# The first layer's own-list gathers wait for the weighted sum four tiles back instead of five

## What was changed

In the loop over the tiles, GpSimd's own gathers of tile t wait until `s_pv` has reached t - 3 (the weighted sum of tile t - 4 is done) instead of t - 4 (the weighted sum of tile t - 5). The wait begins with tile 4 instead of 5. The five buffers and all else stay as they are.

```diff
                 for t in range(T - 1):
-                    if t >= GR:
-                        pool.wait_ge(s_pv, t - GR + 1)
+                    if t >= GR - 1:
+                        pool.wait_ge(s_pv, t - GR + 2)
                     gather_own(t, 0, K, s_g[0][t % GR])
                     gather_shared(t)
```

## What the kernel has to compute

```python
# first layer (cosine attention), KEEP_RATIO = 0.5
h = jnp.maximum(_layernorm(x, axis=-1), 0.0)
Qn = _cos_normalize(h @ Wq.T)
Kn = _cos_normalize(h @ Wk.T)
att = jnp.where(adj > 0, Kn @ Qn.T, NEG)
att = jax.nn.softmax(att, axis=1)
prop = att @ h                      # rows without a neighbour keep h
x = x + (1.0 - KEEP_RATIO) * prop + KEEP_RATIO * h
# second layer (additive attention)
h = jnp.maximum(_layernorm(x, axis=-1), 0.0)
g = h @ W.T + b_W
e = (g @ a1)[:, None] + (g @ a2)[None, :] + b_a[0]
e = jnp.where(e > 0, e, 0.2 * e)
att = jax.nn.softmax(jnp.where(adj > 0, e, NEG_INF), axis=1)
x = x + att @ g
```

## Baseline

| what | value |
|---|---|
| time, median of 3 | 1604.84 us (1604.47 to 1605.89) |
| profiled execution: time / span | 1603.53 us / 1601.4 us |
| GpSimd (POOL) busy | 1105.1 us, 69% |
| TensorE (PE) busy | 1072.3 us, 67% |
| VectorE (DVE) busy | 1049.8 us, 66% |
| ScalarE (ACT) busy | 965.3 us, 60% |
| adjacency loads, 256 of 1 MB | 16.9 us each from issue to landing |
| DMA share of the span's first 20 slices of 40 | 9 tenths or more |
| DMA share of the last 20 slices | 2 tenths |

### Profiler output for the unedited kernel

One profiled execution on the slowest core, in us unless ns is written; L12 is line 12 of the kernel. 1 busy time (PEld: TensorE's weight loads), 2 busy tenths in 40 slices (PEclk: granted clock), 3 DMA queues, 4 the chain that ended last, 5 costly groups with the idle time before them and its releaser, 6 DMA issues.

```text
span 1601.4 us, 21638 instructions
## 1 busy us (share of the span) xinstructions
PE 1072.3 (67%) x5729; PEld 812.2 (51%) x5729; DVE 1049.8 (66%) x4249; ACT 965.3 (60%) x2795; POOL 1105.1 (69%) x1121
## 2 busy tenths in 40 slices
PE   6977778788777878778766255455556555555556
PEld 4653555555555556555556144354445444444445
DVE  6995688878887978887776245445445445545445
ACT  5663867797787868877678554454444454444433
POOL 2247777677677767766674577777777777777774
PEclk9997889899999989989887577877777777777677
DMA  9999999999999999999922222222222222222222
GB/s 360 420 390 392 388 399 400 394 370 394 401 368 387 400 400 366 399 399 402 390 73 46 47 56 58 57 58 57 59 59 57 57 59 59 57 58 57 57 59 44
DMA packets 90472, 358.43 MB, mean 224 GB/s; under 512 B 23653, under 2 KB 36328, under 8 KB 57576
## 3 DMA queue, kind: packets, MB, share of 16 engines
q1 hardware_dynamic: 49128, 277.05, 43.6%
q0 software_dynamic: 34304, 71.42, 17.7%
q10 hardware_dynamic: 6912, 8.52, 1.5%
HBM read 344.18 MB, written 12.72 MB: 223 GB/s over the span
## 4 chain that ended last, share of the span: by engine, by line
POOL 38%; DMA 25%; issue 14%; PE 11%; DVE 7%; ACT 4%; SPq 0%; ACTq 0%; POOLq 0%; DVEq 0%
DMA arena<-in_adj_dram 21%; POOL arena L542 19%; POOL arena L537 12%; POOL arena L965 4%; PE ps L1027 4%; DMA arena<-tab,idx_shared 4%; POOL arena L973 3%; PE ps L1050 2%; ACT prod L1215 1%; PE ps L1062 1%; PE ps L580 1%; PE ps L1064 1%; DMA tab<-arena 1%; PE ps L1008 1%; DVE norm L1379 1%
## 5 line engine op out<-in xcount | busy, mean ns | idle before, releaser
L965 POOL DMA_INDIRECT arena<-tab,idx_own x320 | 324.0, 1012 | 132.0 <-issue 92.1
L542 POOL DMA_INDIRECT arena<-tab,idx_own x320 | 328.9, 1028 | 97.5 <-issue 97.5
L1027 PE MATMUL ps<-arena,fold 128*128 128x512 fp8e4 x1024 | 282.9, 411 | 98.1 <-DMA arena<-in_adj_dram 97.6
L557 PE MATMUL ps<-prod,column 128*128 128x384 f32 (+1 forms) x128 | 105.3, 923 | 315.3 <-DVE prod L633 315.3
L607 ACT ACTIVATE arena<-arena,negm 128x773 f32<-128x773 f32 (+1 forms) x64 | 58.5, 914 | 378.4 <-DVE negm L679 378.4
L973 POOL DMA_INDIRECT arena<-tab,idx_shared x216 | 209.5, 970 | 88.8 <-issue 56.9
L633 DVE TENSOR_TENSOR prod<-ident,arena 128x384 f32<-128x384 f32 (+3 forms) x70 | 39.5, 571 | 346.1 <-DMA arena<-tab,idx_shared 346.1
L537 POOL DMA_INDIRECT arena<-tab,idx_shared x216 | 204.0, 944 | 86.9 <-issue 63.7
L1027 PEld LDWEIGHTS ps<-arena,fold 128*128 128x128 bf16 x1024 | 91.3, 100 | 246.3 <-DMA arena<-in_adj_dram 141.2
L1215 ACT ACTIVATE prod<-prod,arena 128x128 f32<-128x128 f32 x528 | 203.4, 390 | 0.0
L557 PEld LDWEIGHTS ps<-prod,column 128*128 128x128 f32 x128 | 29.8, 289 | 330.3 <-issue 302.0
(11 more groups left out here) (200 smaller groups left out, 2376.7 us busy)
## 6 DMA issues: line engine op xcount, KB each, us to landing
arena<-in_adj_dram SPq DMA_DIRECT2D x256, 1024.0 KB, 16.9
arena<-tab,idx_own POOLq DMA_INDIRECT x640, 2.8
arena<-tab,idx_shared POOLq DMA_INDIRECT x432, 2.6
tab<-arena ACTq DMA_DIRECT2D x16, 260.0 KB, 7.4
tab<-tw ACTq DMA_DIRECT2D x32, 130.0 KB
res<-in_x_dram SPq DMA_DIRECT2D x8, 512.0 KB, 11.7
out_dram<-arena SPq DMA_DIRECT2D x64, 64.0 KB, 1.6
prod<-in_L_gnn_Wq_dram SPq DMA_DIRECT2D x1, 64.0 KB
```

Of the source, the lines that this page charges most:

```text
L542: pool.indirect_dma_start(out=GO[q][:, s, :], out_offset=None, in_=tab1, in_offset=bass.IndirectOffsetOnAxis(ap=idx_own[:, t, s:s + 1], ax ...
L557: last = nc.tensor.matmul(T_ps[t % 4][:, 0:n * P], column[:, 0:1].to_broadcast([P, P]), on_diag[t % 2][:, 0:n, :], start=True, stop=True)
L965: pool.indirect_dma_start(out=G[t % GR][:, s, :], out_offset=None, in_=tab0, in_offset=bass.IndirectOffsetOnAxis(ap=idx_own[:, t, s:s + 1] ...
L1027: last = nc.tensor.matmul(keys_ps[t % 2], fold[:, PIECE_BITS * f + b, :], ring8[m % RING][:, b * WORDS:(b + 1) * WORDS], start=False, stop ...
```

## Measured

The kernel now needs 13.1% more time.

The changed kernel takes 1814.04 us (median of 8, 1811.32 to 1819.97) against 1604.65 us of the kernel before in the same session: 1.131 times as long (95% interval 1.130 to 1.133), 209 us slower. The profiled execution has a span of 1815.7 us.

What follows compares the result with a forecast made beforehand. The prediction took a two-step loop through gathers, products, key bank and folds to bound the first layer: 13.1 us per tile, 1.4 more over 59 tiles, 83 us, giving 1690 us, with a range of 1640 to 1745.

Steps and rivals of the forecast that it cites:

- the sign: Whole kernel: the change makes it slower, chance 0.94; no difference 0.04, faster 0.02.
- The stream set the pace before, and GpSimd had little to spare: First layer before: adjacency stream paces tiles at about 11.7 us; GpSimd's gathers use 10.5 us, its weighted-sum waits total 32.5 us.
- One wait moved by a step closes a loop over two steps: First layer: GpSimd loses its step of lead; the loop spans two TensorE steps instead of three, 25 us or 12.5 per tile.
- Which path the loop takes: Weighted sum, gathers 9.3 us, products 6.3, extraction freeing the key bank 3.4, folds and next weighted sum about 6.
- 6.8 + 6 = 12.8: After the products: 3.4 us to free the key bank, 3.4 for a compaction, then folds and weighted sum about 6.
- A thinner stream lands the gathers earlier and gives some back: First layer: a less loaded stream lands gathers earlier, so 13.1 us per tile, against 12.5, or 14.2 with a compaction.
- The sum: First layer: 1.4 us more per tile over 59 tiles, 83 us.
- The second layer kept its time: Second layer: its time stays the same.
- The way to the other side: First layer: landing shrinks from about 5 to below 3 us, compaction falls into slack, loop fits 11.7 us; 1605 us stays.

## Looking back

### Why the prediction had the sign and a loop over two steps, and missed its path and its size

**The measured outcome and its main cause.** The change made the kernel 209 us slower, 1814.0 against 1604.7 us, where 1690 us, with a range of 1640 to 1745, had been forecast. GpSimd's gathers of a tile now start one step (one tile of every engine's fixed order) later, and this closes a loop over two steps that before ran over three: weighted sum; eight or nine gathers; products; compaction on VectorE, which packs the neighbours found for two later tiles into lists; TensorE's offset matmuls (L1035), which wait for the compaction; and behind them in TensorE's order the next weighted sum. In all, TensorE waited 257.7 us for the compaction, 27.3 us before. Waiting four back only for the tiles whose products precede a compaction, 26 of 59, made the kernel 1.130 times as long, as the whole change did (1.131). Moving the offset matmuls behind a weighted sum, with the wait four back everywhere, brought it down to 1722 us (1.078 times); the same move up to tile 43 in the kernel before changed nothing (0.9995). So TensorE's wait for the compaction is the longest path of the loop, and about 86 of the 209 us are gone without it; the other 122 stay with shorter paths over the same two steps, through the key bank (the PSUM bank into which TensorE folds a tile's adjacency, and which VectorE's extraction frees), the masks that ScalarE makes for TensorE's owners, and the PSUM bank of the weighted sum. No run tells their shares apart.

**The stream set the pace before, and GpSimd had little to spare: right.** From 300 to 700 us the kernel before moved 387 GB/s; the changed kernel moved 299 GB/s from 300 to 900. These are the rows of the two stretches (PE, PEld, DVE, ACT and POOL busy, then TensorE's granted clock, the DMA share and GB/s), first of the kernel before and then of the changed one:

```profile
300.00:700.00 400.00, 319.46 (x1865) 226.09 (x1866) 331.56 (x1607) 315.18 (x1082) 288.96 (x292) 0.93 1.00 387
```
```profile
300.00:900.00 600.00, 384.80 (x2106) 267.18 (x2104) 377.45 (x1817) 361.58 (x1249) 321.71 (x334) 0.81 0.81 299
```

The stream of adjacency pieces now waits for a free one of its six buffers, the ring, and the ring for TensorE's folds. The DMA share was 1.00 and is 0.81, and no engine is busy more than 384.80 of 600 us: nothing is the bottleneck but the loop. That GpSimd had little to spare shows in its wait for the weighted sum, which went from 32.5 to 284.2 us by one step less of lead. The Trainium skill, in "Perfetto Trace Analysis", section "Optimization Strategy", advises to find for each gap the semaphore that it waits on and the instruction that updates it. That is what was needed here, and a step further than the engine that waits most: GpSimd's 284.2 us of waiting name the weighted sum, and TensorE's 257.7 us name what made it late.

**One wait moved by a step closes a loop over two steps: right.** The second weighted sum after one at 494.21 us ended at 526.75, and the gathers that it released began at 527.02.

**Which path the loop takes: wrong, and the larger miss.** The prediction led the loop from VectorE's extraction through the key bank to the next folds, with the compaction counted only as 3.4 us that stand ahead of the extraction. It said 28.4 us for two tiles, 14.2 per tile. The compaction has a reader of its own. TensorE waits for it in the offset matmuls of the same step, before the second half of the folds, and TensorE's fixed order hangs all that follows on that wait. Measured: 4.4 us from the products to the compaction's result, and 12.1 us from there to the end of the next weighted sum, 16.5 together, where the prediction had 6.8 + 6 = 12.8. The whole round was 32.5 us, 16.3 per tile. TensorE waited for the key bank 12.5 us in all, and for the compaction 257.7. The loop that was forecast exists behind the other: with the offset matmuls moved out of the way everywhere, 55 weighted sums took 541 + 213 us, 13.7 us each, and the wait for the key bank was 93.5 us. That this is near the forecast 12.5 to 14.2 us doesn't prove the forecast loop, as the wait for the owners' masks was 120.3 us in the same run.

**In the last stretch the compaction's result comes still later.** From tile 44 on it comes behind the extraction and the decoding, so all three are in the loop. From the timelines of the changed kernel, TensorE's and then VectorE's rows of one round:

```profile
811.59 1.28 PE L1064 MATMUL ps<-arena,diag 128*128 128x130 f32 x10
...
837.70 0.56 PE L1035 MATMUL ps<-spill,below 128*128 128x2 f32 x2 [11.77 <-DVE spilled_to L1460]
...
843.62 1.28 PE L1064 MATMUL ps<-arena,diag 128*128 128x130 f32 x10
...
827.83 0.56 DVE L1511 TENSOR_TENSOR prod<-arena 128x384 f32<-128x384 f32 x1 [2.73 <-DMA arena<-tab,idx_shared]
```

The products start at 827.83 and the offsets at 837.70, 9.9 us later; from weighted sum to weighted sum (812.87 to 844.90) are 32.0 us for two tiles. The round is no longer than the 32.5 us of the earlier one, since less of TensorE's work stands behind the offsets here: 7.2 us from their start to the end of the next weighted sum. The prediction spoke of the compaction as something that stands ahead of the extraction in some steps and did not look at this stretch.

**A thinner stream lands the gathers earlier and gives some back: wrong for most of the layer.** The prediction took 13.1 us per tile where its loop gave 12.5, and 14.2 with a compaction, and counted on this. From the start of the last shared gather to the products were 6.3 us before (405.01 to 411.27) and 5.8 us after (504.50 to 510.27). Wherever the products waited for that gather, it took 5.98 us in the median before (33 times, 200 to 800 us) and 5.85 us after (31 times, 200 to 1000 us). The mean DMA share had fallen from 1.00 to 0.81, but the stream comes in bursts: whenever TensorE frees the ring, up to six pieces of 1 MB are under way. During 27 of the 31 gathers the share was 0.95 or more, as in the second of these rows of the changed kernel. The first shows one of the few that fell between two bursts; it landed in 2.6 us:

```profile
565.01:567.59 2.58, 2.58 (x12) 1.17 (x12) 0.00 (x0) 2.37 (x12) 0.94 (x1) 0.91 0.25 55
504.50:510.27 5.77, 0.00 (x0) 0.00 (x0) 0.90 (x2) 4.32 (x10) 4.55 (x5) 0.76 1.02 402
```

After the adjacency loads had ended it was 2.6 us as well:

```profile
1048.73 0.95 POOL L973 DMA_INDIRECT arena<-tab,idx_shared  x1 [0.30 <-issue]
...
1051.33 0.69 DVE L1511 TENSOR_TENSOR prod<-arena 128x512 f32<-128x512 f32 x1 [3.89 <-DMA arena<-tab,idx_shared]
```

So a gather does land earlier when the DMA engines have little else to do, but few gathers met such a moment. This is read from the traces; no run tested it alone. By the Trainium skill, "DMA: Bandwidth & Descriptors", section "Issuing engines are not separate DMA queues", DMAs issued from different engines run on the same 16 DMA engines and interleave; 5.8 us beside the stream and 2.6 without it agree.

**The sum.** The forecast was 1.4 us more per tile over 59 tiles, 83 us. Between the 4th and the 59th weighted sum the kernel before took 647 us and the changed kernel 846, 11.8 and 15.4 us per tile, 3.6 more. Of the step from 13.1 to 16.3 us in a full round, 1.1 are the giving back that didn't come (14.2 to 13.1) and 2.1 are the longer loop (28.4 to 32.5 us for two tiles), of which the way from the products through TensorE's wait is 3.7 of 4.1 us. The mean stays below 16.3 because many rounds are shorter (28 to 32 us for two tiles), and because in places the turns of 9 and 22 us are broken by steps of 13 to 17 us (14.8 and 17.4 in one). The second layer kept its time within 4 us, as forecast.

**The way to the other side** (landing below 3 us, the compaction in slack, 1605 us) failed on the same two points: the landing stayed at 5.8 us while the stream ran, and the compaction was not in slack, as TensorE waited for it 28 times.

### What to carry to other kernels

A wait that is met most of the time can still hold up a pipeline: in the trace it cost 32.5 us, and one step less of lead cost 209. Before a buffer's release is tightened by a step, walk the loop from the release back to itself through every engine's fixed order, count the steps that it spans, and divide the sum of its latencies by them; look for every semaphore that the late engine feeds, since the first reader in program order counts and not the one that seems to matter. When a loop is found, a second one may lie close behind it (here 13.7 us per tile behind 15.4), and then the removal of one wait gives back less than its rows show (86 us of 257.7).

### What the runs showed of the hardware beyond this

After the 10.8 us in which TensorE waited for the compaction it ran at half clock. The stretches of the changed kernel (columns as in the two rows of windows above):

```profile
498.00:504.00 6.00, 5.97 (x41) 4.44 (x39) 0.78 (x4) 5.44 (x26) 4.54 (x5) 1.00 1.02 408
504.00:514.70 10.70, 0.00 (x0) 0.00 (x0) 5.08 (x27) 4.82 (x10) 8.00 (x9) 0.66 0.76 284
514.70:518.00 3.30, 3.22 (x12) 2.34 (x13) 3.16 (x15) 0.00 (x0) 0.95 (x1) 0.50 0.21 45
...
524.00:528.00 4.00, 4.00 (x32) 3.30 (x31) 3.86 (x21) 3.97 (x21) 0.95 (x1) 1.00 0.99 373
```

The granted clock was 1.00 (2.4 GHz) while TensorE was busy 5.97 of 6 us, 0.50 (1.2 GHz) behind the idle stretch, and 1.00 again from 524 us. Eight fold matmuls took 3.62 us there (at 516.63) and 1.98 us at 522.30. So the loop pays about 1.6 us a round for its own gap in the folds alone, a part of the 12.1 us from the compaction to the next weighted sum. The kernel before had a mean granted clock of 0.93 from 300 to 700 us, so a sum over its rows hardly contains this.
